# Query norm scale applied to the latents as they leave PSUM, single centring products of weights summed on GpSimd, and rewritten queues

### What is the reference?

```python
x = x + 0.5 * ffn(layernorm(x))
x = x + attn(layernorm(x))
x = x + 0.5 * ffn(layernorm(x))

def rmsnorm(x, g):
    var = jnp.mean(x * x, axis=-1, keepdims=True)
    return x * jax.lax.rsqrt(var + EPS) * g

def attn(h):
    q = rmsnorm(h @ w_qa.T, g_qa) @ w_qb.T            # 16 heads x (128 plain + 64 rotary)
    ckv = h @ w_kva.T                                  # 64 latents + 64 rotary
    kv = rmsnorm(ckv[..., :64], g_kva) @ w_kvb.T       # keys and values of 16 heads
    # rotary turn of both rotary parts, causal softmax(q k^T * QD**-0.5) v
    return out @ w_o.T

def ffn(xf):
    logits = jnp.repeat(sigmoid(xf @ router_W.T), 2, axis=-1) + biases
    # the top 8 of 64 kept, divided by their sum, times 8
    return xf @ base_W.T + 2.0 * ((xf @ A.T) * gating) @ B.T
```

### Which lines change?

The diagonal product and its eviction are gone. VectorE scales the two columns of g_qa once (`gq`), at the head of its queue; the latents are copied unscaled, turned, and scaled per partition as they leave PSUM, in two ScalarE instructions, and VectorE forms the low part with the same scale. GpSimd adds the two halves of the weights (`pair`), so that each centring product is one product instead of two. The queues of all four engines are rewritten; of them the parts around these stages and the end are shown.

```diff
@@ -62,51 +62,51 @@
     "tensor": """
-        fill.0.6 fill.0.8 fill.0.13 fill.0.15 fill.0.24 fill.0.2 fill.0.18 fill.0.19 fill.0.11 turn_x_f.0.0
-        fill.0.25 turn_x_f.1.0 route_f.0.0 route_f.1.0 gains.0.0 base_f.0.0 center.0.0 turn_h_f.0.0 base_f.1.0
-        turn_h_f.1.0 lora_f.0.0 lora_f.1.0 absorb.0.0 turn_x_q.0.0 absorb.1.0 turn_x_q.1.0 qkv.0.0 qkv.1.0
-        latents.0.0 center.0.1 latents.1.0 chunk.0.0 absorb.0.1 absorb.1.1 chunk.1.0 absorb.0.2 absorb.1.2
-        keys.0.0 chunk.0.1 turn_q.0.0 absorb.0.3 absorb.1.3 turn_q.1.0 chunk.0.2 scores.0.0 keys.1.0 chunk.0.3
-        turn_q.0.1 chunk.1.1 wvo.0.0 turn_q.0.2 turn_p.0.0 scores.0.1 turn_q.0.3 scores.0.2 chunk.1.2 scores.0.3
...
-        turn_p.1.6 values.1.4 turn_p.1.7 values.1.5 values.1.6 values.1.7 project.1.1 project.1.2 project.1.3
-        turn_h_b.0.0 keep.0.0 turn_x_b.1.0 route_b.1.0 keep.0.3 base_b.0.0 keep.0.1 base_b.1.0 lora_b.0.0
-        turn_h_b.1.0 lora_b.1.0
+        fill.0.6 fill.0.8 fill.0.13 fill.0.15 fill.0.24 fill.0.2 turn_x_f.0.0 fill.0.18 turn_x_f.1.0 fill.0.19
+        fill.0.11 route_f.0.0 route_f.1.0 base_f.0.0 base_f.1.0 fill.0.25 turn_h_f.0.0 lora_f.0.0 turn_h_f.1.0
+        center.0.0 lora_f.1.0 turn_x_q.0.0 absorb.0.0 absorb.1.0 turn_x_q.1.0 qkv.0.0 qkv.1.0 latents.0.0
+        center.0.1 latents.1.0 chunk.0.0 absorb.0.1 absorb.1.1 chunk.1.0 absorb.0.2 absorb.1.2 chunk.0.1
+        absorb.0.3 absorb.1.3 keys.0.0 turn_q.0.0 chunk.0.2 turn_q.1.0 scores.0.0 chunk.0.3 keys.1.0 turn_q.0.1
+        wvo.0.0 turn_q.0.2 scores.0.1 chunk.1.1 turn_q.0.3 scores.0.2 turn_p.0.0 scores.0.3 chunk.1.2 scores.1.0
...
+        values.1.4 values.1.5 values.1.6 turn_p.1.7 project.1.1 values.1.7 project.1.2 project.1.3 keep.0.0
+        turn_x_b.1.0 turn_h_b.0.0 route_b.1.0 base_b.0.0 keep.0.3 base_b.1.0 lora_b.0.0 keep.0.1 turn_h_b.1.0
+        lora_b.1.0
     "scalar": """
-        turn_x_f.0.0 turn_x_f.1.0 gate_f.0.0 gate_f.1.0 gains.0.0 turn_h_f.0.0 turn_h_f.1.0 turn_x_q.0.0
-        rotary_w.0.0 turn_x_q.1.0 rotary_w.0.1 absorb.0.0 latents.0.0 squares.0.0 latents.1.0 squares.1.0
-        chunk.0.0 absorb.0.1 chunk.1.0 absorb.0.2 rotary_w.0.2 rotary_w.0.3 turn_q.0.0 chunk.0.1 absorb.0.3
-        keys.0.0 chunk.0.2 turn_q.1.0 chunk.0.3 exps.0.0 keys.1.0 turn_q.0.1 chunk.1.1 turn_q.0.2 turn_p.0.0
-        turn_q.0.3 exps.0.1 chunk.1.2 exps.0.2 wvo.0.0 exps.0.3 turn_q.1.1 turn_p.0.1 exps.1.0 wvo.0.1 chunk.1.3
...
-        gate_b.0.0 turn_p.1.5 exps.1.7 turn_p.1.6 turn_p.1.7 o.1.1 o.1.2 o.1.3 turn_x_b.1.0 turn_h_b.0.0
-        gate_b.1.0 turn_h_b.1.0
+        turn_x_f.0.0 turn_x_f.1.0 gate_f.0.0 gate_f.1.0 turn_h_f.0.0 turn_h_f.1.0 turn_x_q.0.0 rotary_w.0.0
+        turn_x_q.1.0 rotary_w.0.1 absorb.0.0 squares.0.0 latents.0.0 squares.1.0 latents.1.0 chunk.0.0
+        absorb.0.1 chunk.1.0 rotary_w.0.2 rotary_w.0.3 absorb.0.2 chunk.0.1 absorb.0.3 keys.0.0 turn_q.0.0
+        chunk.0.2 turn_q.1.0 chunk.0.3 turn_q.0.1 wvo.0.0 turn_q.0.2 exps.0.0 chunk.1.1 turn_q.0.3 keys.1.0
+        exps.0.1 turn_p.0.0 exps.0.2 chunk.1.2 exps.0.3 wvo.0.1 turn_p.0.1 turn_q.1.1 exps.1.0 turn_p.0.2
...
+        turn_p.1.5 exps.1.7 turn_p.1.6 gate_b.0.0 o.1.1 turn_p.1.7 o.1.2 o.1.3 turn_x_b.1.0 gate_b.1.0
+        turn_h_b.0.0 turn_h_b.1.0
     "vector": """
-        norm_f.0.0 norm_f.0.1 norm_f.1.0 shift_f.0.0 norm_f.1.1 shift_f.1.0 gains.0.0 gate_f.0.0 gate_f.0.1
+        gains.0.0 norm_f.0.0 norm_f.0.1 shift_f.0.0 norm_f.1.0 norm_f.1.1 shift_f.1.0 gate_f.0.0 gate_f.0.1
         gate_f.0.2 gate_f.1.0 gate_f.0.3 gate_f.1.1 gate_f.0.4 gate_f.0.5 gate_f.1.2 gate_f.0.6 gate_f.1.3
-        gate_f.1.4 gate_f.1.5 gate_f.1.6 center.0.0 add_f.0.0 norm_q.0.0 norm_q.0.1 add_f.1.0 norm_q.1.0
-        norm_q.1.1 raw.0.0 absorb.0.0 raw.1.0 latents.0.0 center.0.1 latents.1.0 key_rotary.0.0 key_rotary.1.0
-        rotate.0.0 keys.0.0 absorb.0.1 keys.1.0 rotate.1.0 absorb.0.2 absorb.0.3 keys_low.0.0 rotate.0.1
-        scores.0.0 turn_q.1.0 rotate.0.2 invert.0.0 scale_p.0.0 rotate.0.3 keys_low.1.0 scores.0.1 rotate.1.1
...
-        scale_p.1.7 gate_b.0.1 gate_b.0.2 gate_b.0.3 gate_b.0.4 o.1.1 gate_b.0.5 o.1.2 o.1.3 gate_b.0.6
-        add_p.1.0 norm_b.1.0 norm_b.1.1 gate_b.1.0 gate_b.1.1 gate_b.1.2 gate_b.1.3 gate_b.1.4 gate_b.1.5
-        gate_b.1.6 add_b.0.0 add_b.1.0
+        gate_f.1.4 gate_f.1.5 gate_f.1.6 add_f.0.0 center.0.0 norm_q.0.0 add_f.1.0 norm_q.0.1 raw.0.0 norm_q.1.0
+        absorb.0.0 norm_q.1.1 raw.1.0 latents.0.0 center.0.1 latents.1.0 key_rotary.0.0 keys.0.0 absorb.0.1
+        rotate.0.0 absorb.0.2 rotate.1.0 key_rotary.1.0 rotate.0.1 absorb.0.3 keys.1.0 keys_low.0.0 turn_q.1.0
+        rotate.0.2 scores.0.0 rotate.0.3 scores.0.1 invert.0.0 scale_p.0.0 scores.0.2 keys_low.1.0 rotate.1.1
...
+        gate_b.0.1 gate_b.0.2 o.1.1 o.1.2 gate_b.0.3 o.1.3 gate_b.0.4 gate_b.0.5 add_p.1.0 norm_b.1.0 norm_b.1.1
+        gate_b.0.6 gate_b.1.0 gate_b.1.1 gate_b.1.2 gate_b.1.3 gate_b.1.4 gate_b.1.5 gate_b.1.6 add_b.0.0
+        add_b.1.0
     "gpsimd": """
-        norm_f.0.0 norm_f.1.0 norm_q.0.0 rotary_w.0.0 norm_q.1.0 rotary_w.0.1 rms.0.0 rms.1.0 rotate.0.0
-        rotate.1.0 rotary_w.0.2 rotary_w.0.3 rotate.0.1 rotate.0.2 rotate.0.3 rotate.1.1 rotate.1.2 rotate.1.3
-        norm_b.0.0 norm_b.1.0
+        norm_f.0.0 norm_f.1.0 pair.0.0 norm_q.0.0 pair.0.1 rotary_w.0.0 norm_q.1.0 rms.0.0 rotary_w.0.1 rms.1.0
+        rotate.0.0 rotary_w.0.2 rotate.1.0 rotary_w.0.3 rotate.0.1 rotate.0.2 rotate.0.3 rotate.1.1 rotate.1.2
+        rotate.1.3 norm_b.0.0 norm_b.1.0
     """,
@@ -156,8 +156,9 @@
         nhalf = sb("nhalf", [P, 2])
         table_warm = sb("table_warm", [P, 2])
         rms_eps = sb("rms_eps", [P, 1])
-        gdiag = sb("gdiag", [P, 2 * P])
-        gqs = sb("gqs", [P, 2 * P])
+        gq = sb("gq", [P, 2])
+        qkv_pair = sb("qkv_pair", [P, QKV])
+        fw_pair = sb("fw_pair", [P, FW])
         wq_hi = sb("wq_hi", [P, 2, NH, KD], F32R)
         wq_lo = sb("wq_lo", [P, 2, NH, KD], F32R)
         wvo_hi = sb("wvo_hi", [P, NH // 2, H], F32R)
@@ -240,7 +241,7 @@
         wv_loaded, wo_loaded, stored = sem("wv_loaded"), sem("wo_loaded"), sem("stored")
         pool_consts, pads_ready = sem("pool_consts"), sem("pads_ready")
         center_psum, centered = sem("center_psum"), sem("centered")
-        gdiag_ready, gqs_psum, gqs_ready = sem("gdiag_ready"), sem("gqs_psum"), sem("gqs_ready")
+        gq_ready, pair_ready = sem("gq_ready"), sem("pair_ready")
         absorb_ready, absorb_hi, absorb_out = sem("absorb_ready"), sem("absorb_hi"), sem("absorb_out")
         rotary_hi, rotary_out = sem("rotary_hi"), sem("rotary_out")
         wvo_ready, wvo_half, wvo_out = sem("wvo_ready"), sem("wvo_half"), sem("wvo_out")
@@ -347,6 +348,15 @@
                 pool.wait_ge(ms_eps_ready, t + 1)
                 nc.gpsimd.tensor_tensor(rms[:, t, :], ms_eps[:, t, :], nhalf[:], ALU.pow).then_inc(rms_ready, 1)
 
+            def pair_sum(i):
+                if i == 0:
+                    pool.wait_ge(qkv_w_loaded, 16)
+                else:
+                    pool.wait_ge(route_w_loaded, 16)
+                    pool.wait_ge(base_w_loaded, 16)
+                w, dst = (fw, fw_pair) if i else (qkv_wt, qkv_pair)
+                nc.gpsimd.tensor_tensor(dst[:], w[:, 0, :], w[:, 1, :], ALU.add).then_inc(pair_ready, 1)
+
             def rotary_low(c):
                 heads = chunk_heads(c)
                 pool.wait_ge(rotary_hi, c + 1)
@@ -368,6 +378,8 @@
                     norm(stage[-1], t)
                 if stage == "rms":
                     rms_norm(t)
+                if stage == "pair":
+                    pair_sum(i)
                 if stage == "rotary_w":
                     rotary_low(i)
                 if stage == "rotate":
@@ -376,10 +388,6 @@
 
         @block.scalar
         def _(act):
-            def query_gains():
-                act.wait_ge(gqs_psum, 1)
-                nc.scalar.copy(gqs[:], score_ps[0][:, 0:2 * P]).then_inc(gqs_ready, 1)
-
             def gate(name, t):
                 f = ffn[name]
                 act.wait_ge(f["route_ready"], t + 1)
@@ -409,8 +417,10 @@
 
             def latents(t):
                 act.wait_ge(latents_psum, t + 1)
-                nc.scalar.copy(qlT[:, :, tile_cols(t)], side_ps["f"][t][:, 0:2 * P].rearrange("p (k s) -> p k s", k=2))\
-                    .then_inc(latents_hi, 1)
+                act.wait_ge(gq_ready, 1)
+                for part in range(2):
+                    nc.scalar.activation(qlT[:, part, tile_cols(t)], side_ps["f"][t][:, part * P:(part + 1) * P], ACT.Copy,
+                                         scale=gq[:, part:part + 1]).then_inc(latents_hi, 1)
 
             def keys(t):
                 act.wait_ge(keyT_psum, t + 1)
@@ -479,8 +489,6 @@
             act.dma_start(gains[:], gains_in).then_inc(gains_loaded, 16)
             act.dma_start(lora_t[0:R, :], lora_b).then_inc(lora_loaded, 16)
             for stage, t, i in stages("scalar"):
-                if stage == "gains":
```

(91 more changed lines are left out.)

### Where does the old version spend its time?

How to read it: one execution, slowest core, us unless ns; L and a number is a source line. 1 busy time by engine, 2 the same in 40 slices (tenths; PEclk the granted TensorE clock), 3 DMA queues, 4 the chain that set the end, 5 groups by cost and what they waited for, 6 DMA issues and landing times.

```text
span 78.1 us, 1858 instructions; the slowest of 8 cores (76.1 to 78.1 us)
## 1 busy us (share of the span) xinstructions
PE 71.5 (91%) x610; PEld 59.1 (76%) x610; DVE 52.1 (67%) x228; ACT 47.0 (60%) x140; POOL 26.4 (34%) x52
## 2 busy tenths in 40 slices
PE   4999899999999899899999999999999999978930
PEld 4987665867778787659898779799988997948610
DVE  0091896658999066372858999999969669653830
ACT  6103411565657755885999999995988685512010
POOL 5045000599767977517330305300005200004000
PEclk9999999999999999999999999999999999999999
DMA  1779987999999820000000000000000000000011
GB/s 22 208 138 278 280 193 134 301 312 334 274 342 375 369 117 17 0 4 0 0 4 0 8 0 0 0 4 8 0 0 0 0 0 0 8 0 0 0 67 67
DMA packets 3321, 7.56 MB, mean 97 GB/s; under 512 B 560, under 2 KB 1904, under 8 KB 3184
## 3 DMA queue, kind: packets, MB, share of 16 engines
q1 hardware_dynamic: 3088, 7.31, 31.2%
q10 hardware_dynamic: 224, 0.13, 0.7%
HBM read 7.18 MB, written 0.26 MB: 95 GB/s over the span
## 4 chain that ended last, share of the span: by engine, by line
PE 72%; DMA 9%; DVE 5%; issue 4%; ACT 3%; SPq 3%; ACTq 0%
PE bank L766 15%; PE bank L930 11%; PE bank L900 9%; DMA qkv_wt<-in_qkv_w 9%; PE bank L961 7%; PE bank L866 6%; PE bank L881 5%; PE bank L976 4%; PE bank L805 3%; PE bank L785 3%; PE bank L815 3%; PE bank L838 3%; SPq L292 3%; PE bank L979 2%; ACT qb_nope L459 1%
## 5 line engine op out<-in xcount | busy, mean ns | idle before, releaser
L459 ACT ACTIVATE qb_nope<-qb_nope,low 128x128 f32<-128x128 f32 (+1 forms) x32 | 14.3, 449 | 0.3 <-DVE low L682 0.2
L682 DVE CUSTOM_DVE_ANT_0 qb_nope<-bank,consts 128x128 f32<-128x128 f32 (+1 forms) x32 | 9.8, 354 | 3.5 <-issue 3.5
L364 POOL TENSOR_TENSOR qnat<-qr 128x256 f32<-128x256 f32 x8 | 5.9, 733 | 9.3 <-DVE qr L671 9.3
L468 ACT COPY probT<-bank 128x512 f32<-128x512 f32 x12 | 7.1, 593 | 2.3 <-PE bank L766 2.1
L697 DVE TENSOR_TENSOR qb_nope<-qb_nope,inv 128x512 f32<-128x512 f32 x12 | 8.0, 684 | 0.1
L360 POOL TENSOR_TENSOR qr<-qnat,consts 128x256 f32<-128x256 f32 x8 | 6.4, 806 | 4.7 <-ACT qnat L442 4.7
L766 PE MATMUL bank<-consts,qb_nope 128*128 128x128 f32 x48 | 7.4, 277 | 0.2 <-DVE qb_nope L697 0.2
L442 ACT ACTIVATE qnat<-bank,rms 128x512 f32<-128x512 f32 x8 | 5.5, 686 | 3.0 <-PE bank L900 3.0
L331 POOL TENSOR_SCALAR b_var<-b_mv 128x1 f32<-128x1 f32 x2 | 0.8, 424 | 18.6 <-DVE b_mv L555 18.6
L900 PE MATMUL bank<-wq_hi,qlT 128*128 128x512 f32 x16 | 6.9, 433 | 0.0
L961 PE MATMUL bank<-probT,kc 128*64 128x128 f32 x96 | 6.3, 277 | 0.0
(11 more groups left out here) (150 smaller groups left out, 179.8 us busy)
## 6 DMA issues: line engine op xcount, KB each, us to landing
wo_t<-in_wo_t SPq DMA_DIRECT2D x1, 2048.0 KB, 18.1
qb_nope<-in_qb_nope SPq DMA_DIRECT2D x2, 384.0 KB, 9.5
qb_nope<-in_qb_nope SPq DMA_DIRECT2D x1, 768.0 KB, 11.8
wk_raw<-in_wk SPq DMA_DIRECT2D x1, 512.0 KB, 9.2
rotary_raw<-in_rotary SPq DMA_DIRECT2D x2, 256.0 KB, 9.8
rotary_raw<-in_rotary SPq DMA_DIRECT2D x1, 512.0 KB, 13.0
wv_raw<-in_wv SPq DMA_DIRECT2D x1, 512.0 KB, 13.8
qkv_wt<-in_qkv_w SPq DMA_DIRECT2D x1, 320.0 KB, 7.0
```

The source lines that it names most:

```text
L364: nc.gpsimd.tensor_tensor(qnat[:, n % QBUF, :, KL:KD], qr1[:, n % 2], qr2[:, n % 2], ALU.add).then_inc(rot_ready, 1)
L459: last = nc.scalar.activation(prob[:, n % BUF, part], neg[:, n % BUF, part], ACT.Exp, scale=-1.0, bias=low[:, t, h:h + 1], accum_out=den[: ...
L468: nc.scalar.copy(probT[:, n % BUF, :], probT_ps[:]).then_inc(probT_ready, 1)
L682: last = nc.vector.tensor_tensor_reduce(neg[:, n % BUF, part], score_ps[n % 2][:, part], mask[:, S - width:S], 1.0, BIG, ALU.add, ALU.min, ...
```

### How long did it take before?

| what | value |
|---|---|
| time, median of 3 runs (lowest to highest) | 80.15 us (79.78 to 80.32) |
| span of the profiled execution, slowest core | 78.1 us |
| spans of the 8 cores in it | 76.1 to 78.1 us |
| granted TensorE clock in it | 0.991 to 1.000 |
| TensorE busy | 71.5 us (91%) |
| VectorE busy | 52.1 us (67%) |
| ScalarE busy | 47.0 us (60%) |
| GpSimd busy | 26.4 us (34%) |

### What was expected?

TensorE bounds the kernel where the change acts; 0.3 + 0.7 - 0.2 - 0.2 = 0.6 us gained, plus perhaps 0.3 from rewritten queues: 80.15 - 0.9 gives 79.3 us, range 78.1 to 80.5.

### What happened to the run time?

Slower: a run takes 2.2% more time than it did.

The changed kernel took 81.95 us (median of 4 runs, 81.68 to 82.30) against 79.97 us of the kernel before on the same chip: a ratio of 1.0225, 95% interval 1.0173 to 1.0277. It became slower by 2.2%, where 1% faster was forecast.

What follows compares the result with a forecast made beforehand.

Steps and rivals of the forecast that it cites:

- the rewritten queues as a gain: Between 28 and 32 us: the rewritten queues may close some idle stretches, perhaps 0.3 us gained.
- the stretch ahead of the latents: Second base product moved ahead of the query-weight wait at 9.96 us; early gain may shrink to some 0.3 us.
- the second centring product between their turns: Between the latents' two turns: 0.67 us goes, against about 0.2 us more for ScalarE's eviction in two instructions.
- GpSimd's additions: Two GpSimd additions of about 1 us each, ahead of the products that need them; expected to fit.
- The rival with a slower time: GpSimd's additions delay rotary low parts and norm scale, first query chunk 1 us later: 81.2 us; slower by over 1%, 0.14.
- The end (0.2 us lost): Gated tile's turn (0.28 us) between the last turn of x and last routing product, on the path: about 0.2 us lost.

### Why was the prediction wrong?

**The main cause.** The change was slower (81.95 against 79.97 us, ratio 1.0225) because of the order of the rewritten queues and not because of the new arithmetic. With the filling products and the late part of all four queues put back in their old order, and the new arithmetic kept, the kernel took 80.63 us where the kernel before, beside it on the same chip, took 80.64 us, a ratio of 1.002 (0.997 to 1.007); with the fills alone put back it was still at 1.017. In the medians over the 8 cores, 1.05 of the 1.76 us lost lie between the first query chunk and the end of the projection, and all but 0.05 us of that ahead of the first scores. Most of that part comes from the place of one operation in VectorE's queue, the low part of the last absorbed weights. With it moved back ahead of a rotary product (and the filling products back too) the time from the first chunk to the first scores, 9.45 us before and 10.57 us after, was 9.52 us on the three cores where TensorE ran through.

**The step that failed: the rewritten queues as a gain.** The forecast held the new queues worth perhaps 0.3 us, from idle stretches between 28 and 32 us. They did close the one that lies there, a wait of 0.34 us behind the first scores, but opened a longer one just ahead of these scores. TensorE's idle time between 18.5 and 36 us, the gaps of its timeline added up, rose from 0.35 to 1.26 us in the median core, and the largest piece was a wait of 0.79 us ahead of the first scores (core 0) for the low part of the last absorbed weights. In VectorE's new queue that operation stood behind a rotary product that took 1.38 us beside a GpSimd subtraction of 1.34 us, and takes 0.28 us where GpSimd does nothing beside it. With this one operation moved ahead of the rotary product (and the fills back) the ratio fell from 1.017 to 1.008, and the time from the first chunk to the end of the projection by 0.62 us. That could have been read from the diff: in the old queue the low part comes ahead of that rotary product, and the first scores wait for all four low parts. With the old late queues this time fell by another 0.45 us. That part lies ahead of the first scores and goes with a stop of TensorE inside the last absorbed weights, where it waits for nothing that the profile shows: with the one word moved five of eight cores had it, with the old late queues one. It also stands in the kernel before, on two cores, and its cause is open, as is whether the order has a part in it.

The new queue also changes more often between half-width and full-width products (22 against 18 times behind the first chunk). That is not the cause: the four more changes all stand behind the first scores, where the whole cost of the new order is 0.05 us (40.09 against 40.04 us). The kernel that took them out again ran into a wait of 1.17 us for ScalarE and took 83.24 us, a ratio of 1.039.

**The step left out: the fills.** The forecast did not look at where the ten products by ones had gone, as they compute nothing. Before, nine of them kept TensorE at work up to the first turn; after, six did, and on core 7 it idled for 1.72 us ahead of it. Then two more stood between the second turn and the routing products. The granted clock in the records of that core stays at 1.00 in both kernels, but the durations show two levels, 1.7 to 1.8 times apart, which fits the levels of 1.2 and 2.4 GHz: the turns at 5.7 and 6.6 us take 0.66 us for two products, later ones 0.38 us. The eight routing products took 1.58 us against 1.13 us and started 0.9 us later, so that the first gate exponential came 1.2 us later on that core (1.0 us in the median), and the gating chain behind it with it. In the two kernels with six fills ahead of the first turn (the change as made, and the kernel before with only the fills moved) the routing products took 1.58 to 2.02 us on 15 of 16 cores; in the six kernels with nine they took 1.13 to 1.51 us on all 48. The kernel before with only the fills moved became slower, 1.011 (1.002 to 1.020). The Trainium skill, "TensorE: Matmul & The Clock Gate", section "What's actually happening", says that the array starts at 1.2 GHz and goes to 2.4 GHz once it is kept busy; the slow first products agree with that. In its section "Seeing it yourself" it warns that recorded clock events can be unreliable, which agrees with records of 1.00 beside products of 1.7 times the duration. The rate, and not the two fills queued ahead of the routing, makes this loss, as far as the cores tell: one core of the kernel after had its turns at the higher level (0.41 us), and there, with the same fills in the way, the exponential came at 7.50 us, against 8.51 us on a core whose first turn also started at 5.2 us. A small part of the later start may have another cause: scaling g_qa now stands first in VectorE's queue and waits for its load, and the first operation on x starts at 4.05 us instead of 3.60 us in the medians. It was not tried alone.

**The gains of the arithmetic (0.3 and 0.5 us).** The forecast gave 0.3 us to the stretch ahead of the latents and 0.5 us net to the second centring product between their turns. The second is a loss of 0.3 us instead: from the first turn of the latents to the first query chunk it took 1.54 us before and 1.85 to 1.86 us in every kernel with the new arithmetic (medians). The centring product shrank by 0.59 us (1.35 to 0.76) as said, but the eviction in two instructions took 0.63 us instead of 0.37 us and the low part 0.36 us instead of 0.29 us, and TensorE now reaches the chunk first and waits 0.35 us for it. With the weight halves summed by two products each again the 1.86 us did not change, so the centring product was not the limit there. A product taken out in front of a join is worth only the difference to the other branch. The first 0.3 us is not shown: in the four kernels with the new arithmetic and the old place of the fills the first query and key product came at 14.30 to 14.93 us and the first query chunk at 18.74 to 19.30 us, against 14.61 and 19.05 us before. By time there is no gain (ratio 1.002).

**GpSimd's additions.** They took 0.86 and 0.93 us against "about 1 us", and they fit ahead of their products. The rival with a slower time had them delay the rotary low parts and the norm scale, and TensorE behind these. The first two rotary low parts did start later (17.65 and 20.91 us instead of 15.50 and 17.72 us on core 7), but TensorE waited for neither. What the additions did touch is VectorE: beside the first addition an operation of the gating chain took 0.67 us on core 0 and 0.51 us on core 7 instead of about 0.2 us. The Trainium skill, "GPSIMD Engine Reference", section "Specifications", says that the two engines share their interfaces to the on-chip memory SBUF and contend when a VectorE instruction has two inputs there, or is in a mode that uses two ports. The rotary product of 1.38 us, with two such inputs, agrees, and so does the low part, which has one input in PSUM and took 0.69 us beside a subtraction of 1.29 us. The operation of 0.67 us has a single input; which mode it ran in no row shows. Without the sums on GpSimd, and with two products per centring again, the kernel with the fills back took 81.39 us against 81.84 us with the sums, a difference inside the intervals (ratios 1.014 and 1.017).

**The end (0.2 us lost).** Right in kind, too large: 0.06 us in the medians, since the turn of the gated tile now lies in the wait for the copy of x and delays the routing product little.

**The range.** 78.1 to 80.5 us did not hold 81.95 us. A rewrite of four queues was given a gain of 0.3 us and one way to a loss, through GpSimd; the order behind the first chunk alone cost 1.05 us, more than the 0.6 us that the arithmetic was to bring.

### What carries over to other kernels?

When a diff rewrites hand-made queues, compare for each wait what now stands ahead of its producer on the producer's own engine, above all operations with two on-chip inputs beside GpSimd work: one word in front of a producer cost 0.6 us in the median core here, and 1.05 us where nothing else held TensorE. Products that compute nothing are part of the schedule; count them up to the first real product and between it and the first critical one. Keep arithmetic and order apart when trying a change: here the arithmetic with its early queues came to nothing by time, and the order to the whole loss. Before explaining a remainder, place it: a split at the first scores ruled out the changes of width, which stand behind them.
